# Cross queries placed in the next attention pass, cross scores placed behind the values

### Which function is being tuned?

```python
x = x + attn(layernorm(x))            # 16 heads, causal windows of 64 tokens, then W_out
x = x + xattn(layernorm(x), ctx, ctx) # below
x = x + ffn(layernorm(x))             # shared MLP and one expert weighted by a top-2 gate

def xattn(x, k, v):                   # h = 2 heads of 128
    Q, K, V = x @ Wh, k @ Wh, v @ Wh  # per head
    scores = Q @ K.T / sqrt(128)      # per sequence
    A = max(abs((scores * decay).sum(over the 16 sequences)), 1)
    O = A @ V
    Y = groupnorm(O)
    return (relu(x @ wg) * Y) @ wo
```

### What does the change do?

In passes 2 to 6, `cross_queries(i-2)` now stands behind the product of the attention output (`y`) and before the first turning of the probabilities, into `o_bank`; `cross_scores(i-2)` stands behind the values, before the turning of the attention. Pass 1 keeps no cross queries. The queries of chunks 5 and 6 are both made after the passes, in two banks, with `cross_values(4)` between them and the scores of chunk 5. On ScalarE the copy into `qpT` moves from the end of a pass to between the third exponential and the copy of the new queries. The number of products and copies is the same as before.

```diff
--- before.py
+++ after.py
@@ -509,6 +509,9 @@
                 exps(i, 1)
                 probsT_out(i, 0)
                 exps(i, 2)
+                if i > 1:
+                    act.wait_ge(qp_ps, i - 1)
+                    copy_out(o_bank, qpT[:, :, :], qp_sb)
                 q_out(i + 1, g_bank[0])
                 probsT_out(i, 1)
                 exps(i, 3)
@@ -534,14 +537,8 @@
                 if gated:
                     act.wait_ge(w_ps, i)
                     gate_out(i - 1, g_bank[0])
-                if i > IN_PASS:
-                    act.wait_ge(qp_ps, i)
-                    copy_out(g_bank[0], qpT[:, :, :], qp_sb)
                 act.wait_ge(attT_ps, i + 1)
                 copy_out(o_bank, attT[0][:, :, :], attT_hi)
-                if gated:
-                    act.wait_ge(qp_ps, i)
-                    copy_out(g_bank[1], qpT[:, :, :], qp_sb)
 
             act.wait_ge(zeros_set, 1)
             act.activation(exp_warm[:, :], zeros[:, 0:1], ACT.Exp)
@@ -619,8 +616,11 @@
             copy_out(g_bank[0], attT[0][:, :, :], attT_hi)
             act.wait_ge(w_ps, 4)
             gate_out(3, u_bank[0])
+            act.wait_ge(qp_ps, 6)
+            copy_out(u_bank[1], qpT[:, :, :], qp_sb)
+            act.wait_ge(qp_ps, 7)
             act.wait_ge(sc_ps, 6)
-            copy_out(u_bank[1], qpT[:, :, :], qp_sb)
+            copy_out(u_bank[3], qpT[:, :, :], qp_sb)
             act.wait_ge(vx_ps, 6)
             copy_out(u_bank[2], v_all[:, 5, :, :], va_sb)
             act.wait_ge(x1nT_ps, 8)
@@ -1329,8 +1329,6 @@
 
             def attention(i):
                 scores(i)
-                if i > 1:
-                    cross_scores(i - 2)
                 pe.wait_ge(hT_hi, i + 2)
                 if 1 < i <= IN_PASS + 1:
                     pe.wait_ge(w_sb, i - 1)
@@ -1345,9 +1343,12 @@
                 if i > 0:
                     pe.wait_ge(wag_lo, 1)
                     pe.wait_ge(attT_hi, i)
-                    if i > 1:
-                        pe.wait_ge(qp_sb, i - 1)
                     tokens(both(g_bank[1]), attT, wout, D, 0, y_ps, (attT_lo, i))
+                if i > 1:
+                    if i == 2:
+                        pe.wait_ge(gram_lo, 1)
+                    pe.wait_ge(x1nT_lo, i - 1)
+                    cross_queries(i - 2, o_bank)
                 turn_probs(i, 0)
                 pe.wait_ge(k_sb, i + 2)
                 features(g_bank[0], wqkv, 0, hT, q_ps)
@@ -1366,6 +1367,8 @@
                     pe.wait_ge(x1n_sb, TPC * i)
                     turn(u_bank[1], x1n, x1nT_ps)
                 values_wait(i)
+                if i > 1:
+                    pe.wait_ge(qp_sb, i - 1)
                 values(i, 0, O_BANKS[0])
                 pe.wait_ge(vt_sb, i + 2)
                 values(i, 1, O_BANKS[1])
@@ -1375,15 +1378,9 @@
                     pe.wait_ge(q_sb, i + 2)
                     pe.wait_ge(x1nT_hi, i)
                     features(g_bank[0], wg, 0, x1nT_of(i - 1), w_ps, (x1nT_lo, i))
-                if i > IN_PASS:
-                    pe.wait_ge(q_sb, i + 2)
-                    pe.wait_ge(x1nT_hi, i)
-                    cross_queries(i - 1, g_bank[0], (x1nT_lo, i))
+                if i > 1:
+                    cross_scores(i - 2)
                 attention_turn(o_bank, i)
-                if gated:
-                    if i == 1:
-                        pe.wait_ge(gram_lo, 1)
-                    cross_queries(i - 1, g_bank[1])
 
             pe.wait_ge(zeros_set, 1)
             stay_awake(WAKE)
@@ -1412,7 +1409,6 @@
                 attention(i)
 
             scores(NC - 1)
-            pe.wait_ge(qp_sb, 6)
             cross_keys(g_bank[0])
             pe.wait_ge(attT_hi, 7)
             tokens(both(g_bank[1]), attT, wout, D, 0, y_ps, (attT_lo, 7))
@@ -1438,10 +1434,13 @@
             features(u_bank[0], wg, 0, x1nT_of(3), w_ps)
             pe.wait_ge(attT_hi, 8)
             tokens(both(o_bank), attT, wout, D, 0, y_ps, (attT_lo, 8))
-            cross_queries(6, u_bank[1])
+            cross_queries(5, u_bank[1])
+            pe.wait_ge(w_sb, 3)
+            cross_queries(6, u_bank[3])
+            cross_values(4, g_bank[1])
             cross_scores(5)
-            cross_values(4, g_bank[1])
             cross_values(5, u_bank[2])
+            pe.wait_ge(qp_sb, 7)
             cross_values(7, u_bank[3])
             pe.wait_ge(x1n_sb, 16)
             turn(g_bank[0], x1n, x1nT_ps)
```

### What did one profiled run look like?

How to read it: one execution, slowest core, us unless ns; L and a number is a source line. 1 busy time by engine, 2 the same in 40 slices (tenths; PEclk the granted TensorE clock), 3 DMA queues, 4 the chain that set the end, 5 groups by cost and what they waited for, 6 DMA issues and landing times.

```text
span 206.2 us, 5999 instructions
## 1 busy us (share of the span) xinstructions
PE 198.6 (96%) x2417; PEld 188.5 (91%) x2417; DVE 163.1 (79%) x410; ACT 133.8 (65%) x266; POOL 85.6 (42%) x173
## 2 busy tenths in 40 slices
PE   7799998999999999999999999999999999999993
PEld 5598788999999999999998999999989999999992
DVE  1799598779679797998794994644899999998684
ACT  3557847757857958679588564245898877565520
POOL 3495864091091081373010010104789466663400
PEclk9999999999999999999999999999999999999999
DMA  6976695111111112201211200000000011020113
GB/s 181 384 250 163 182 304 161 37 42 37 38 37 36 41 40 47 60 21 35 54 29 38 46 3 0 3 0 0 0 5 0 0 54 51 3 100 3 52 54 102
DMA packets 14204, 13.89 MB, mean 67 GB/s; under 512 B 1888, under 2 KB 12768, under 8 KB 14048
## 3 DMA queue, kind: packets, MB, share of 16 engines
q1 hardware_dynamic: 13888, 13.39, 22.7%
q10 hardware_dynamic: 288, 0.12, 0.4%
HBM read 7.34 MB, written 2.10 MB: 46 GB/s over the span
## 4 chain that ended last, share of the span: by engine, by line
PE 81%; DVE 10%; ACT 3%; DMA 2%; issue 1%; DVEq 0%; SPq 0%; ACTq 0%
PE g_bank L1214 15%; PE g_bank L1199 11%; PE u_bank L1199 8%; PE u_bank L1248 6%; PE u_bank L1185 6%; PE c_bank L1214 4%; PE c_bank L1296 4%; PE o_bank L1263 4%; PE g_bank L1263 4%; PE u_bank L1239 3%; PE g_bank L1283 2%; DVE probs L812 2%; DVE rowmax L810 2%; PE u_bank L1214 2%; DMA wqkv_raw<-in_w_qkv_dram 2%; PE u_bank L1314 2%
## 5 line engine op out<-in xcount | busy, mean ns | idle before, releaser
L303 POOL TENSOR_TENSOR ve<-mv,ln_eps 128x2 f32<-128x2 f32 x16 | 3.1, 197 | 78.3 <-DVE mv L787 78.3
L493 ACT ACTIVATE probs<-probs 128x512 f32<-128x512 f32 x32 | 20.2, 630 | 17.2 <-DVE probs L812 16.7
L812 DVE TENSOR_TENSOR probs<-u_bank,rowmax 128x512 f32<-128x512 f32 x32 | 22.1, 691 | 1.1
L810 DVE TENSOR_REDUCE rowmax<-u_bank 128x8 f32<-128x512 f32 x32 | 21.6, 676 | 0.9 <-PE u_bank L1239 0.9
L501 ACT ACTIVATE probsT<-u_bank 128x512 f32<-128x512 f32 x32 | 18.5, 596 | 4.7 <-PE u_bank L1248 4.7
L1248 PE MATMUL u_bank<-first_sb,probs 128*128 128x128 f32 x128 | 18.7, 275 | 1.2 <-ACT probs L493 1.2
L1248 PEld LDWEIGHTS u_bank<-first_sb,probs 128*128 128x128 f32 x128 | 14.4, 140 | 2.2 <-ACT probs L493 1.8
L784 DVE BATCH_NORM_STATS2 bn<-x_all 128x6 f32<-128x256 f32 x32 | 12.0, 416 | 4.7 <-DMA x_all<-in_x_dram 4.4
L497 ACT ACTIVATE u_bank<-mask_full 128x512 f32<-128x512 f32 x28 | 15.2, 614 | 0.0
L1199 PE MATMUL g_bank<-hT_hi,wqkv_hi 128*128 128x256 f32 x64 | 11.5, 302 | 0.4 <-ACT hT_hi L470 0.3
L305 POOL TENSOR_TENSOR rs<-ve,minus_half 128x2 f32<-128x2 f32 x16 | 11.2, 698 | 1.3
(11 more groups left out here) (292 smaller groups left out, 618.3 us busy)
## 6 DMA issues: line engine op xcount, KB each, us to landing
v_pairs<-v_tok SPq DMA_DIRECT2D x32, 68.0 KB, 2.3
v_all<-in_ctx_dram SPq DMA_DIRECT2D x1, 2048.0 KB, 11.9
k_two<-kT SPq DMA_DIRECT2D x56, 32.0 KB, 2.0
out_dram<-x_all SPq DMA_DIRECT2D x7, 256.0 KB, 2.2
x_all<-in_x_dram SPq DMA_DIRECT2D x1, 1280.0 KB, 9.9
w_raw<-in_weights_dram SPq DMA_DIRECT2D x1, 1032.0 KB, 5.6
x_all<-in_x_dram SPq DMA_DIRECT2D x3, 256.0 KB, 4.7
wqkv_raw<-in_w_qkv_dram SPq DMA_DIRECT2D x3, 256.0 KB, 4.0
```

What stands on the lines that cost most here:

```text
L493: act.activation(p[:, :, :, :], p[:, :, :, :], ACT.Exp, scale=ATT_SCALE).then_inc(exp_sb, 1)
L810: dve.tensor_reduce(rowmax[:, j, :], bank, AX_X, ALU.max).then_inc(max_sb, 1)
L812: dve.tensor_tensor(probs[j][:, :, :, :].rearrange("p u h k -> p (u h) k"), bank, rowmax[:, j, :].unsqueeze(2).broadcast_to([P, TPC * KT * ...
```

### What were the times without the change?

| what | value |
|---|---|
| time, median of 3 runs | 208.15 us (208.08 to 208.18) |
| the profiled execution, its own time | 208.01 us |
| its span, first to last instruction | 206.2 us |
| TensorE (PE) busy | 198.6 us, 96% |
| VectorE (DVE) busy | 163.1 us, 79% |
| ScalarE (ACT) busy | 133.8 us, 65% |
| the chain that ended last, PE / DVE / ACT | 81% / 10% / 3% |
| granted TensorE clock | 1.000 |

### What happened to the run time?

The edit hardly moved the run time (+0.45%).

The changed kernel took 209.11 us (median; 208.99 to 209.16), the kernel before 208.13 us beside it (208.06 to 208.18). The ratio is 1.0045, with a 95% interval from 1.0035 to 1.0055: slower by 0.98 us. The granted clock was 1.000 in both profiles.

The account below looks back on a forecast made before the run. TensorE was taken to bound the kernel; -0.5 us from the new places and +0.4 us given back made it about 0.1 us faster: 208.05 us, range 207.3 to 208.9.

Parts of the forecast that it names:

- TensorE as what bounds the kernel: Passes 2 to 6: TensorE's list runs nearly without a gap; the change only reorders it, so no product is saved.
- the new places to win about 0.1 us per query product: Five cross query products in the passes, each cheaper behind a product of the same form: about 0.1 us each, 0.5 in all.
- the old price, 0.92 us: Cross scores, moved behind the values: taken at the 0.92 us they cost behind the attention scores.
- the earlier arrival at the fourth block: TensorE, with 0.72 us of cover for 0.92, comes about 0.2 us earlier and waits; half the passes pinned, 0.4 us back.
- these cross scores are longer, by 0.1 us: Behind the values: cross scores (0.92 us) stand in for the queries (0.82 us), 0.1 us longer.
- the product that pass 1 loses and the one that the stretch after the passes gains cancel: Pass 1 has one product fewer, the stretch after the passes one more; together no change.
- Its strongest way to a slower kernel: ScalarE's copy into qpT delays the fourth exponential by 0.2 us in each of five passes: 209.1 us; slower overall 0.26.

### Why was the prediction wrong?

The main cause: the attention passes run in step with a loop through VectorE, from the turning of the attention (a transposition on TensorE) over the split of its result into a high and a low part, four row maxima and subtractions and the statistics to the fourth exponential, and back over the turning of the probabilities and the values. In passes 3 to 6 the change put a group of about 0.99 us (the cross scores) where one of 0.81 to 0.83 us (the cross queries) had stood on this loop; in pass 2 it added the scores to it, 0.89 us. Elsewhere in the pass TensorE came earlier and waited for the fourth exponential in each of passes 2 to 6: the turning of the last two blocks rose by 0.99 us over these passes, which grew by 0.89 us. Before them the kernel gained 0.66 us and behind them it lost 0.8 us; in all it lost 0.98 us. With VectorE's statistics cut from 256 to 64 columns (part of the variance left out), and nothing else touched, the new order and the old one both took 207.56 us.

- The forecast began with TensorE as what bounds the kernel, its list merely reordered. Half right. No product was added, but in passes 4 to 6 the kernel before was already held by the loop through VectorE. The sign was in the trace of before: the last two turnings took 0.93 to 0.98 us in these passes, and 0.87 us in passes 2 and 3.
- It took the new places to win about 0.1 us per query product, 0.5 us in all. Right for the queries, too large as a sum. The five query products fell by 0.60 us in all (to 0.71 us from 0.81 to 0.89), but the cross scores, for which the forecast took the old price, 0.92 us, in the new place too, rose by 0.28 us over the five passes, and other neighbours changed as well. With the shorter statistics, which free both orders of the wait in these passes, the new order is shorter by only 0.12 us over them.
- It then let the earlier arrival at the fourth block turn into a wait in half of the passes, 0.4 us given back. This is the step that failed. That there would be a wait, and for the fourth exponential, was right, but the wait was mis-sized: 0.99 us, in all five passes. (The 0.4 us does not follow from its own terms either: half of five passes at 0.2 us is 0.5 us.) The forecast treated the wait as a gain that is lost, which can cost no more than the gain. In a closed loop, what is added behind the values comes back as added time, whatever TensorE saves elsewhere in the pass: passes 2 to 6 grew by 0.28, 0.19, 0.17, 0.11 and 0.14 us. In pass 5 this is the 0.16 us behind the values less 0.06 us that the split came earlier, with ScalarE's copy no longer ahead of it. The forecast had even seen that these cross scores are longer, by 0.1 us, but it gave them no term of their own that can exceed the saving. Moving one of their four products out of this place, to behind the attention scores, gave 0.8 us back (208.31 us).
- With these sizes the sum over the five passes is 0.12 us won and 0.99 us more wait, 0.87 us slower, where 0.89 us was measured.
- It let the product that pass 1 loses and the one that the stretch after the passes gains cancel. Nearly. Up to the scores of pass 2 the kernel gained 0.66 us, after the passes it lost 0.8 us. With the short statistics it cancels: 0.81 us gained by the new order, 0.7 us lost. Of the 0.88 us of the removed product only 0.71 us came off in pass 1, since the attention scores begin 0.53 us after a turning of the attention that they follow directly, where the cross query product began 0.36 us after it.
- Its strongest way to a slower kernel was ScalarE's copy ahead of the new queries, at 209.1 us. That this time was met is luck: with that copy cut from 0.59 to 0.17 us in four passes the kernel took 209.01 us, and ScalarE only waited longer for VectorE.

What stays open: why the attention scores begin 0.53 us after the turning and a query product 0.36 us. No run here isolates it, nor which neighbours took what the queries and the scores leave of the sum.

### What carries over to other kernels?

When a pipelined pass repeats, add up its period along each loop of engines before pricing a move, and ask which loop the old place and the new place lie on: work added to the binding loop costs its length in every pass, and work taken from a stretch with slack gives nothing. An engine at 96% can still be led by another at 79%. Two signs showed it here: waits that are listed for the weight loads and not for the matmuls, and, finer, a group of matmuls whose distance to the next group is longer than that of the same group between the same neighbours in another pass. Where two engines' loops are this close, a small move decides: placing a quarter of the cross scores elsewhere took back 0.8 of the 0.98 us, though it brought the kernel only to the time of before (208.31 us beside 208.10).

### What did the runs show that had not been expected?

The list of the matmuls' waits does not show the waits of the fourth block: it gives 1.2 us in three waits on the probabilities for the kernel before and for the one after alike. The list of the weight loads does, 1.8 us in three waits before and 3.1 us in eight after. In the matmuls' busy time the waits pass for work: the turnings of the probabilities rose from 18.7 to 19.5 us of it with the same 128 matmuls. The waits of passes 4 to 6 before the change, 0.06 to 0.11 us, stand in neither list and show only in the distances.

And the shorter statistics made the old order faster as well, from 208.10 to 207.56 us, although passes 2 to 6 gained only 0.17 us there; the start of the scores of pass 2 came 0.37 us earlier. Pass 1 waits for the fourth exponential too, in either order: its weight loads stood idle for 0.96 us before the change and for 0.54 us with the shorter statistics.
